# Value tiles two places behind the key tiles in place of three, in the projection stretch of a fused attention kernel

## The chip, the cores and the metric

The kernel runs on one core of one Trainium2 chip. The core has TensorE (PE, matrix products), VectorE (DVE), ScalarE (ACT), GpSimd (POOL) and SyncE (SP, which here only issues DMA). The metric is the device time of one execution in microseconds, lower is better. The profile is one more execution; its span is measured inside its time.

## What the reference computes

The input `x` has 32 batches of 32 tokens with 512 features. Three layers follow one another, each added to its input: a small conditional network with a two-pass state-space mixer, grouped-query attention over a paged cache followed by a feed-forward layer with a router. Only the attention's beginning matters here:

```
q = einsum('bsd,ed->bse', x, Wq).reshape(bsz, seqlen, 32, 128)
k = einsum('bsd,ed->bse', x, Wk).reshape(bsz, seqlen, 8, 128)
v = einsum('bsd,ed->bse', x, Wv).reshape(bsz, seqlen, 8, 128)
q = _rope(_rmsnorm(q, q_norm_w), pos)
k = _rope(_rmsnorm(k, k_norm_w), pos)
k_all = concatenate([kc, k], axis=1)     # kc, vc: 16 pages of 32 rows from the cache
v_all = concatenate([vc, v], axis=1)
```

## The kernel before

All engines run programs of their own and meet at semaphores. The work is staged: conditional network and mixer (to about 179 us of the span), keys and values (to about 284), queries (to about 480), attention over 256 units (to about 1010), output projection, feed-forward. The change lies in the second stage.

**Tiles.** Keys and values have 1024 tokens by 1024 columns each. A tile is 128 tokens by 512 columns, so there are 16 key tiles k0 to k15 and 16 value tiles v0 to v15; tiles 0 to 7 use the first half of the weight (512 columns), 8 to 15 the second. Numbers are kept as a high and a low 16-bit half, so TensorE makes a tile of 12 matmuls (`project`, L1816). The list `KV_ORDER` names the order of the 32 tiles, and five engines go through this list, each with its own share per tile. Tile number `at` goes to PSUM bank `at % 4`, so its matmuls wait until the tile four places earlier has been read (`bank_read`).

**A key tile n.** ScalarE squares it (L884, L886), then takes the root for tile n-1 (`key_rms`, L891) and copies the transposed tile n-2 (`key_high`, L896). VectorE applies the rotation (L1390, L1393), sums squares (L1397), inverts for n-1 (L1401) and makes the low half of n-2 (L1406). POOL adds the two parts of the rotation of n (L651) and scales tile n-1 (`scale_key`, L645). TensorE, behind the matmuls of k(n), transposes the scaled tile n-2 with four transposes (`turn_heads`, L1830). The last two, tiles 14 and 15, are transposed behind v14 and v15:

```
                if kind == "k" and n >= 2:
                    turn_heads(n - 2, n - 2, s_kn)
                elif kind == "v" and n >= 14:
                    turn_heads(n, n, s_kn)
```

**A value tile n.** ScalarE copies the high half (`value_high`, L926), VectorE the low half (`value_low`, L1411), and SyncE stores both (L487). There are four buffers, so the copy of tile n waits for the store of tile n-4:

```
                if n >= 4:
                    act.wait_ge(s_vst[n % 4], 16 * (n // 4))
```

**What else is in the queues.** With each key tile and each even value tile goes one chunk of the value cache, which is split into halves: ScalarE copies the high half (`cache_high`, L913), issues the load of the chunk after next but one (L903) and the store of the chunk before (L908), both behind POOL's low half of the chunk before (`cache_low`, L638). Weights are loaded by SyncE into two landing buffers (L461) and split by ScalarE (`split_weights`, high half, L803) and VectorE (low half, L1246). The second key weight is split once k7 has used the first, ahead of k8; the second value weight behind v7; the first query weight behind k15. The code puts these splits behind the ScalarE and VectorE work of v5, v7 and k15.

SyncE first runs a loop that checks the page numbers. It has issued the first two weights before it. Then it issues the second key and value weights (1 MB each, at 206.23 and 206.70 us), and then, in a loop over the value tiles, their stores; in that loop it loads two more weights behind tiles 8 and 10, and stores the first keys behind tile 13. The key stores share the `stage` buffers with the squares of the query tiles that follow.

Of the kernel before, what the change touches and what calls it, by code (L numbers as in the profile page):

```python
# [62 lines left out]
def columns(pack):  # L63
# [27 lines left out]
WSCALE = 256.0  # L91
QTURNS = 4
WSLOTS = [(name, n) for n in range(2) for name in ("wkT", "wvT")] + [("wqT", n) for n in range(HK)]
KV_ORDER = [("k", 0), ("k", 1), ("k", 2)] + [t for n in range(5) for t in (("v", n), ("k", n + 3))] + \
    [("v", 5), ("v", 6), ("v", 7), ("k", 8), ("k", 9), ("k", 10)] + [t for n in range(8, 13) for t in (("v", n), ("k", n + 3))] + \
    [("v", 13), ("v", 14), ("v", 15)]
K_AT = [KV_ORDER.index(("k", n)) for n in range(KTILES)]
V_AT = [KV_ORDER.index(("v", n)) for n in range(VTILES)]
UNITS = B * HK
# [11 lines left out]
def encoder_attention_memory(nc, t):  # L111
    with ExitStack() as ctx:
# [485 lines left out]
        def _(pool):  # L598
# [32 lines left out]
            for n in range(2 * KC):  # L631
                h, k = n // KC, n % KC
# [3 lines left out]
            def cache_low(c):  # L636
                pool.wait_ge(s_vch, c + 1)
                pool.tensor_tensor(vcut[c % OUT16][:, 1, :], vland[c % LAND], vcut[c % OUT16][:, 0, :],  # L638
                                   ALU.subtract).then_inc(s_vcl, 1)

            def scale_key(n):
                pool.wait_ge(s_kr2, n + 1)
                pool.wait_ge(s_add, n + 1)
                x = heads(ab[:, n % 4, 0, :])
                pool.tensor_tensor(x, x, bc(kms[:, n, :], 2, [P, REP, D]), ALU.mult).then_inc(s_kn, 1)  # L645

            chunk = 0
            for kind, n in KV_ORDER:
                if kind == "k":
                    pool.wait_ge(s_ab, n + 1)  # L650
                    pool.tensor_tensor(ab[:, n % 4, 0, :], ab[:, n % 4, 0, :], ab[:, n % 4, 1, :], ALU.add).then_inc(s_add, 1)  # L651
                    if n >= 1:
                        scale_key(n - 1)
                elif n == 13:
                    scale_key(KTILES - 1)
                if kind == "k" or n % 2 == 0:
                    cache_low(chunk)
                    chunk += 1
# [92 lines left out]
        def _(act):  # L751
# [46 lines left out]
            def split_weights(n, par):  # L798

                par %= 2  # L800
                act.wait_ge(s_w[par], 8 * n + 16 - 8 * par)
                after(act, s_pj, [0, 0, K_AT[7] + 1, V_AT[7] + 1, K_AT[15] + 1][n] if n < 5 else WTILES * (n - 1))
                act.activation(w16[:, par, 0], wland[:, par], ACT.Copy, scale=WSCALE).then_inc(s_wh, 1)  # L803
# [71 lines left out]
            for n in range(2 * KC):  # L875
                h, k = n // KC, n % KC
# [4 lines left out]
            def squares(out, at, sums):  # L881

                for r in range(2):
                    act.activation(out[:, D * r:D * r + D], bank(at % 4)[:, D * r:D * r + D], ACT.Square, scale=1 / WSCALE,  # L884
                                   accum_out=sums[:, r:r + 1]).then_inc(s_sq, 1)
                act.activation(out[:, 2 * D:], bank(at % 4)[:, 2 * D:], ACT.Square, scale=1 / WSCALE).then_inc(s_sq, 1)  # L886

            def key_rms(n):
                act.wait_ge(s_red, n + 1)
                act.wait_ge(s_sq, 3 * n + 3)  # L890
                act.activation(kms[:, n, :], kms[:, n, :], ACT.Sqrt, bias=eps_qk[:, :], scale=1.0 / D).then_inc(s_kr1, 1)  # L891

            def key_high(n):
                c, h, m = n // TILES, n // 4 % 2, n % 4
                act.wait_ge(s_turn, n + 1)
                act.activation(ko16[h][:, 4 * m:4 * m + 4, 0, 4 * c:4 * c + 4, :], turned_heads(n), ACT.Copy).then_inc(s_eh, 1)  # L896
# [13 lines left out]
            def cache_high(c):  # L910
                act.wait_ge(s_land[c % LAND], 16 * (c // LAND) + 16)
                after(act, s_vout[c % OUT16], 16 * (c // OUT16))
                act.activation(vcut[c % OUT16][:, 0, :], vland[c % LAND], ACT.Copy).then_inc(s_vch, 1)  # L913
                if c + 3 < CHUNKS:
                    cache_load(c + 3)
                if c >= 1:
                    cache_store(c - 1)
# [4 lines left out]
            def value_high(n):  # L922
                act.wait_ge(s_pj, V_AT[n] + 1)
                if n >= 4:
                    act.wait_ge(s_vst[n % 4], 16 * (n // 4))
                act.activation(vo16[n % 4][:, 0], bank(V_AT[n] % 4), ACT.Copy, scale=1 / WSCALE).then_inc(s_vh, 1)  # L926

            chunk = 0
            for kind, n in KV_ORDER:
                if kind == "k":  # L930
                    act.wait_ge(s_pj, K_AT[n] + 1)
                    if n >= 2:
                        act.wait_ge(s_red, n - 1)
                    squares(ksq[n % 2], K_AT[n], kms[:, n, :])
                    if n >= 1:
                        key_rms(n - 1)
                    if n >= 2:
                        key_high(n - 2)
                    if n == 15:
                        split_weights(4, 0)  # L940
                else:
                    value_high(n)
                    if n == 13:
                        key_rms(KTILES - 1)
                    elif n == 5:
                        split_weights(2, 0)
                    elif n == 7:
                        split_weights(3, 1)
                if kind == "k" or n % 2 == 0:
                    cache_high(chunk)  # L950
                    chunk += 1
# [182 lines left out]
        def _(dve):  # L1134
# [107 lines left out]
            def split_weights(n, par):  # L1242

                par %= 2
                dve.wait_ge(s_wh, n + 1)
                dve.scalar_tensor_tensor(out=w16[:, par, 1], in0=wland[:, par], scalar=WSCALE, in1=w16[:, par, 0],  # L1246
                                         op0=ALU.mult, op1=ALU.subtract).then_inc(s_wl, 1)
# [126 lines left out]
            for n in range(2 * KC):  # L1374
                h, k = n // KC, n % KC
# [10 lines left out]
            def rotate(n, at, tab):  # L1386

                m, x, out = n % TILES, heads(bank(at % 4)), [heads(ab[:, n % 4, c, :]) for c in range(2)]
                at = tabs[:, tab, D * m:D * m + D]
                dve.tensor_tensor(out[0], x, bc(at, 1, [P, REP, D]), ALU.mult)  # L1390
                for lo in (0, 64):
                    at = tabs[:, tab + 1, D * m + lo:D * m + lo + 64]
                    ins = dve.tensor_tensor(out[1][:, :, lo:lo + 64], x[:, :, 64 - lo:D - lo], bc(at, 1, [P, REP, 64]), ALU.mult)  # L1393
                ins.then_inc(s_ab, 1)

            def sum_squares(src, sums):
                dve.tensor_reduce(sums[:, 2:4], src[:, 2 * D:].rearrange("p (r d) -> p r d", d=D), AXX, ALU.add).then_inc(s_red, 1)  # L1397

            def inverse_rms(n):
                dve.wait_ge(s_kr1, n + 1)  # L1400
                dve.reciprocal(kms[:, n, :], kms[:, n, :]).then_inc(s_kr2, 1)  # L1401

            def key_low(n):
                c, h, m = n // TILES, n // 4 % 2, n % 4
                dve.wait_ge(s_eh, n + 1)
                dve.tensor_tensor(ko16[h][:, 4 * m:4 * m + 4, 1, 4 * c:4 * c + 4, :], turned_heads(n),  # L1406
                                  ko16[h][:, 4 * m:4 * m + 4, 0, 4 * c:4 * c + 4, :], ALU.subtract).then_inc(s_po, 1)
# [5 lines left out]

            for kind, n in KV_ORDER:
                if kind == "k":
                    dve.wait_ge(s_sq, 3 * n + 3)
                    if n >= 4:
                        dve.wait_ge(s_turn, n - 3)
                    rotate(n, K_AT[n], 2)
                    sum_squares(ksq[n % 2], kms[:, n, :])  # L1420
                    if n >= 1:
                        inverse_rms(n - 1)
                    if n >= 2:
                        key_low(n - 2)
                    if n == 15:
                        split_weights(4, 0)
                else:
                    value_low(n)
                    if n == 13:
                        inverse_rms(KTILES - 1)  # L1430
                    elif n == 5:
                        split_weights(2, 0)
                    elif n == 7:
                        split_weights(3, 1)
# [23 lines left out]
            for at in range(QTURNS * QTILES):  # L1458
                n, slot = at % QTILES, 4 + at // WTILES
# [167 lines left out]
        def _(pe):  # L1627
# [210 lines left out]
            def bank_read(at):  # L1838

                kind, n = KV_ORDER[at]  # L1840
                pe.wait_ge(s_ab if kind == "k" else s_ve, n + 1)
# [300 lines left out]
```

## Time and profile before

| | us |
|---|---|
| time before, median of 3 runs (lowest to highest) | 1242.76 (1242.14 to 1244.89) |
| the profiled execution's own time | 1242.43 |
| its span in the profile | 1240.6 |
| TensorE busy in the span | 1175.4 (95%) |
| VectorE busy | 851.3 (69%) |
| ScalarE busy | 743.4 (60%) |
| POOL busy | 661.0 (53%) |
| mean granted TensorE clock | 0.978 of full |

The profile gives for each engine how long it was busy and, for each idle stretch, what ended it. Times in the timeline count from the start of the span. The own time is 1.8 us above the span; a difference in the span is a difference in the time.

### The profile page before, as it was taken

What the parts mean: (1) busy time and instruction counts of PE and PEld (TensorE: products, weight loads), DVE (VectorE), ACT (ScalarE), POOL (GpSimd) and SP (SyncE); (2) the same over time, 40 slices, a digit from 0 to 9 for tenths busy, and PEclk for the clock granted to TensorE, in tenths of its full rate; (3) what the DMA queues carried; (4) which work ended last, traced back from release to release, by engine and by line L of the source; (5) the groups of instructions that cost most, each with busy time, mean ns of one, the idle gap of its engine ahead of it and who ended that gap; (6) DMA issues with size and microseconds to landing.
All of it is one profiled execution on the core that took longest, in us unless ns stands there. A gap on an engine that the chain in (4) does not pass through costs nothing.

```text
span 1240.6 us, 32581 instructions
## 1 busy us (share of the span) xinstructions
PE 1175.4 (95%) x9539; PEld 762.8 (61%) x9539; DVE 851.3 (69%) x1880; ACT 743.4 (60%) x1701; POOL 661.0 (53%) x1097
## 2 busy tenths in 40 slices
PE   9988888899999997999999999999999989999995
PEld 3446454444555553788888888888888864444442
DVE  4585764656788888788888888888888865232335
ACT  3555554555676654778777777787777764222124
POOL 4400036665588847677787777777777820000030
PEclk9989998999999998999999999999999999999996
DMA  6200015579677635787777887877787879643001
GB/s 188 88 1 1 0 34 179 199 241 308 192 216 225 203 91 152 201 222 207 208 207 211 211 211 203 215 212 208 208 208 209 207 215 315 183 137 104 1 1 68
DMA packets 153309, 207.55 MB, mean 167 GB/s; under 512 B 16673, under 2 KB 107169, under 8 KB 152994
## 3 DMA queue, kind: packets, MB, share of 16 engines
q1 hardware_dynamic: 134706, 180.96, 52.9%
q10 hardware_dynamic: 18544, 25.86, 6.4%
q8 instruction: 30, 0.49, 0.2%
q14 instruction: 29, 0.24, 0.1%
HBM read 154.33 MB, written 52.43 MB: 167 GB/s over the span
## 4 chain that ended last, share of the span: by engine, by line
PE 79%; POOL 6%; DVE 4%; issue 4%; ACT 3%; DMA 2%; POOLq 1%; ACTq 0%; DVEq 0%; SPq 0%
PE psum L1893 14%; PE psum L1922 13%; PE psum L1973 13%; PE psum L1816 11%; PE psum L1907 9%; PE psum L1925 2%; PE psum L1830 2%; PE psum L1905 2%; POOL KT L638 1%; PE psum L1655 1%; PE psum L1647 1%; POOL ab L651 1%; PE psum L1719 1%; PE psum L1895 1%; PE psum L1735 1%
## 5 line engine op out<-in xcount | busy, mean ns | idle before, releaser
L1816 PE MATMUL psum<-w,x 128*128 128x512 f16 x1152 | 264.1, 382 | 4.7 <-POOL x L635 1.9
L1494 DVE CUSTOM_DVE_ANT_0 prob<-psum,mask,nrow 128x544 f32<-128x544 f32 x256 | 199.4, 780 | 88.2 <-PE psum L1895 85.5
L702 POOL TENSOR_SCALAR prob<-prob,ri 128x544 f32<-128x544 f32 x256 | 185.0, 723 | 105.5 <-DVE ri L1501 96.2
L1037 ACT ACTIVATE phi<-psum 128x512 f16<-128x512 f32 (+1 forms) x256 | 166.2, 650 | 105.6 <-PE psum L1907 105.5
L1893 PE MATMUL psum<-kring,q 128*128 128x512 f16 x768 | 222.9, 381 | 5.8 <-DMA q<-q_s 2.9
L1922 PE MATMUL psum<-phi,vring 128*128 128x128 f16 x2048 | 206.7, 219 | 1.7 <-DVE plo L1507 1.7
L1507 DVE TENSOR_TENSOR plo<-psum,phi 128x512 f16<-128x512 f32 (+1 forms) x256 | 193.8, 757 | 13.3 <-ACT phi L1037 5.0
L1029 ACT ACTIVATE prob<-prob,mx 128x544 f32<-128x544 f32 x256 | 192.0, 750 | 12.0 <-DVE mx L1494 5.4
L667 POOL COPY kring<-KT 128x256 f32 x512 | 189.1, 401 | 13.7 <-issue 6.1
L1816 PEld LDWEIGHTS psum<-w,x 128*128 128x128 f16 x1152 | 113.3, 98 | 126.2 <-issue 9.4
L1922 PE MATMUL psum<-plo,vring 128*128 128x128 f16 x1024 | 184.7, 219 | 0.0
L1973 PE MATMUL psum<-wo,o 128*128 128x512 f16 x768 | 166.9, 379 | 2.7 <-DVE o L1550 2.7
L1922 PEld LDWEIGHTS psum<-phi,vring 128*128 128x128 f16 x2048 | 168.2, 98 | 1.9 <-ACT phi L1037 1.9
L1907 PE MATMUL psum<-pkb,prob 128*128 128x128 f32 x1024 | 158.4, 277 | 1.1 <-POOL prob L702 1.1
L1895 PE MATMUL psum<-kring,q 128*128 128x32 f16 x768 | 137.2, 179 | 0.0
L1973 PEld LDWEIGHTS psum<-wo,o 128*128 128x128 f16 x768 | 75.1, 98 | 91.9 <-issue 2.9
L1907 PEld LDWEIGHTS psum<-pkb,prob 128*128 128x128 f32 x1024 | 114.3, 141 | 16.5 <-POOL prob L702 1.7
L1893 PEld LDWEIGHTS psum<-kring,q 128*128 128x128 f16 x768 | 75.0, 98 | 69.6 <-issue 4.1
L672 POOL TENSOR_TENSOR ab<-ab 128x512 f32<-128x512 f32 x64 | 81.3, 1270 | 57.3 <-DVE ab L1393 56.4
L747 POOL TENSOR_TENSOR x2T<-x2T,hT 128x4096 f32<-128x4096 f32 x1 | 9.3, 9319 | 181.2 <-DVE hT L1562 181.2
L1922 PEld LDWEIGHTS psum<-plo,vring 128*128 128x128 f16 x1024 | 100.2, 98 | 1.4
L1390 DVE TENSOR_TENSOR ab<-psum,tabs 128x512 f32<-128x512 f32 x80 | 55.2, 690 | 66.1 <-ACT stage L886 33.3
(286 smaller groups left out, 1891.6 us busy)
## 6 DMA issues: line engine op xcount, KB each, us to landing
vring<-vc_s SPq DMA_DIRECT2D x512, 128.0 KB, 3.0
q_s<-stage SPq DMA_DIRECT2D x16, 1024.0 KB, 5.6
o_s<-oring SPq DMA_DIRECT2D x32, 512.0 KB, 2.6
q<-q_s SPq DMA_DIRECT2D x31, 512.0 KB, 3.3
oland<-o_s SPq DMA_DIRECT2D x8, 1792.0 KB, 11.6
KT<-in_vc ACTq DMA_DIRECT2D x32, 256.0 KB, 3.5
vc_s<-KT ACTq DMA_DIRECT2D x32, 256.0 KB, 4.3
wland<-in_wqT SPq DMA_DIRECT2D x8, 1024.0 KB, 8.9
```

The lines of the kernel that those rows point to most:

```text
L667: pool.tensor_copy(kring[:, par, n, :], KT[:, ds(page * (HK * S), HK * S)]).then_inc(s_kc, 1)
L702: pool.tensor_scalar(prob[:, slot, :], prob[:, slot, :], ri[:, slot:slot + 1], PSCALE, ALU.mult, ALU.mult).then_inc(s_pn, 1)
L1029: act.activation(prob[:, slot, :], prob[:, slot, :], ACT.Exp, bias=mx[:, slot:slot + 1], scale=-1.0, accum_out=rs[:, slot:slot + 1]).then_ ...
L1037: act.activation(phi[:, half, LC * u:LC * u + LC + P * u], turned(u), ACT.Copy).then_inc(s_ph, 1)
L1494: dve.tensor_tensor_reduce(out=prob[:, slot, :], in0=score(k), in1=mask[:, k // 8 % 2, :], scale=nrow[:, k // 8 % 2, group(k):group(k) + 1 ...
L1507: dve.tensor_tensor(plo[:, half, at], turned(u), phi[:, half, at], ALU.subtract).then_inc(s_pl, 1)
L1816: mm = pe.matmul(out, lhsT=lhsT, rhs=rhs, start=(k == 0 and a + b == 0), stop=(k == KC - 1 and a == 1))
L1893: pe.matmul(s[:, 0:LC].rearrange("p (a c) -> p a c", c=S), lhsT=q, rhs=kring16[:, par, 0:NPP, l, S * g:S * g + S], start=m == 0, stop=m == 2)
L1895: mm = pe.matmul(s[:, LC:LK], lhsT=q, rhs=kring16[:, par, NPP, l, S * g:S * g + S], start=m == 0, stop=m == 2)
L1907: mm = pe.transpose(bank(4 + u)[:, P * c:P * c + P], prob[:, slot, P * c:P * c + P], G("ident"))
L1922: pe.matmul(o, lhsT=vring[:, par, c, l, D * g:D * g + D], rhs=part[:, half, at], start=(c == 0 and l == 0 and part is phi), stop=False)
L1973: mm = pe.matmul(bank(m), lhsT=o16[:, par, a, r, P * m:P * m + P], rhs=wo16[:, par, b, r, :], start=first and par + r + n == 0, stop=last ...
```

## The change

The order of the 32 tiles. Before, three key tiles stand at the head of each half and a value tile follows three places of n behind its key; after, two and two. The work of the last key (its root, its inverse and its scaling) moves from v13 to v14, and the split of the second key weight from v5 to v6, on ScalarE and VectorE; POOL scales the last key in v14.

Order before: k0 k1 k2 v0 k3 v1 k4 v2 k5 v3 k6 v4 k7 v5 v6 v7, k8 k9 k10 v8 k11 v9 k12 v10 k13 v11 k14 v12 k15 v13 v14 v15.

Order after: k0 k1 v0 k2 v1 k3 v2 k4 v3 k5 v4 k6 v5 k7 v6 v7, k8 k9 v8 k10 v9 k11 v10 k12 v11 k13 v12 k14 v13 k15 v14 v15.

```
-KV_ORDER = [("k", 0), ("k", 1), ("k", 2)] + [t for n in range(5) for t in (("v", n), ("k", n + 3))] + \
-    [("v", 5), ("v", 6), ("v", 7), ("k", 8), ("k", 9), ("k", 10)] + [t for n in range(8, 13) for t in (("v", n), ("k", n + 3))] + \
-    [("v", 13), ("v", 14), ("v", 15)]
+KV_ORDER = [("k", 0), ("k", 1)] + [t for n in range(6) for t in (("v", n), ("k", n + 2))] + \
+    [("v", 6), ("v", 7), ("k", 8), ("k", 9)] + [t for n in range(8, 14) for t in (("v", n), ("k", n + 2))] + [("v", 14), ("v", 15)]
@@ POOL
-                elif n == 13:
+                elif n == 14:
                     scale_key(KTILES - 1)
@@ ScalarE
                     value_high(n)
-                    if n == 13:
+                    if n == 14:
                         key_rms(KTILES - 1)
-                    elif n == 5:
+                    elif n == 6:
                         split_weights(2, 0)
                     elif n == 7:
                         split_weights(3, 1)
@@ VectorE
                     value_low(n)
-                    if n == 13:
+                    if n == 14:
                         inverse_rms(KTILES - 1)
-                    elif n == 5:
+                    elif n == 6:
                         split_weights(2, 0)
                     elif n == 7:
                         split_weights(3, 1)
```

## Rows read from the trace of the kernel before

**Rows 1.** The page, busy time of TensorE: us, share of the span, instructions.
```profile
PE 1175.4 (95%) x9539; PEld 762.8 (61%) x9539; DVE 851.3 (69%) x1880; ACT 743.4 (60%) x1701; POOL 661.0 (53%) x1097
```

**Rows 2.** Timeline of TensorE: start, length, engine, line, operation, count, idle time before.
```profile
179.66 7.07 PE L1816 MATMUL psum<-w,x 128*128 128x512 f16 x32
189.77 1.12 PE L1830 MATMUL psum<-pkb,ab 128*128 128x128 f32 x4 [3.05 <-POOL ab L645]
190.68 7.92 PE L1816 MATMUL psum<-w,x 128*128 128x512 f16 x24
...
198.88 5.34 PE L1816 MATMUL psum<-w,x 128*128 128x512 f16 x24
...
221.42 0.60 PE L1830 MATMUL psum<-pkb,ab 128*128 128x128 f32 x4
221.85 7.93 PE L1816 MATMUL psum<-w,x 128*128 128x512 f16 x36
231.32 2.75 PE L1816 MATMUL psum<-w,x 128*128 128x512 f16 x12 [1.53 <-issue]
...
238.79 0.66 PE L1830 MATMUL psum<-pkb,ab 128*128 128x128 f32 x4 [1.69 <-POOL ab L645]
...
270.77 0.60 PE L1830 MATMUL psum<-pkb,ab 128*128 128x128 f32 x4
...
278.60 0.66 PE L1830 MATMUL psum<-pkb,ab 128*128 128x128 f32 x4 [2.05 <-POOL ab L645]
...
292.10 0.66 PE L1830 MATMUL psum<-pkb,ab 128*128 128x128 f32 x4 [0.60 <-POOL ab L672]
```

**Rows 3.** Granted clock: stretches (us, busy time per engine, PEclk, DMA, GB/s), one TensorE start.
```profile
189.00:189.50 0.50, 0.00 (x0) 0.56 0.90 330
...
195.50:196.00 0.50, 0.50 (x3) 0.61 0.00 0
...
495.57 0.61 PE L1893 MATMUL psum<-kring,q 128*128 128x512 f16 x1 [2.87 <-DMA q<-q_s]
...
498.00:500.00 2.00, 2.00 (x12) 1.11 (x10) 1.11 (x5) 1.43 (x3) 1.56 (x4) 0.58 1.05 244
```

**Rows 4.** Timelines of POOL, ScalarE and VectorE around the fourth value copy.
```profile
188.68 1.04 POOL L645 TENSOR_TENSOR ab<-ab,kms 128x512 f32<-128x512 f32 x1
...
226.91 1.05 POOL L645 TENSOR_TENSOR ab<-ab,kms 128x512 f32<-128x512 f32 x1
...
204.26 0.28 ACT L884 ACTIVATE vo<-psum 128x128 f32<-128x128 f32 x1 [1.99 <-PE psum L1816]
...
220.91 0.60 ACT L926 ACTIVATE KT<-psum 128x512 f16<-128x512 f32 x1 [0.42 <-DMA vn_s<-KT]
222.21 0.63 ACT L913 ACTIVATE KT<-KT 128x512 f16<-128x512 f32 x1 [0.70 <-DMA vc_s<-KT]
...
223.32 0.28 ACT L884 ACTIVATE vo<-psum 128x128 f32<-128x128 f32 x1 [0.48 <-issue]
...
226.33 1.90 ACT L803 ACTIVATE w<-wland 128x2048 f16<-128x2048 f32 x1
...
228.26 2.96 DVE L1246 SCALAR_TENSOR_TENSOR w<-wland,w 128x2048 f16<-128x2048 f32 x1 [1.07 <-ACT w L803]
```

**Rows 5.** DMA issued at 207.2 to 207.3 us (count, KB, us to landing); the stretch to its landing.
```profile
vn_s<-KT SPq DMA_DIRECT2D x1, 256.0 KB, 13.3
...
206.23:220.60 14.37, 14.08 (x70) 6.75 (x69) 7.28 (x18) 6.02 (x20) 10.17 (x10) 1.00 0.95 315
```

**Rows 6.** Timelines of ScalarE, VectorE and POOL at the end of the stretch.
```profile
271.86 0.28 ACT L884 ACTIVATE vo<-psum 128x128 f32<-128x128 f32 x1 [2.36 <-PE psum L1816]
...
288.41 0.28 ACT L884 ACTIVATE stage<-psum 128x128 f32<-128x128 f32 x1 [3.15 <-DMA k_s<-stage]
...
275.26 2.38 DVE L1246 SCALAR_TENSOR_TENSOR w<-wland,w 128x2048 f16<-128x2048 f32 x1
...
275.46 3.09 POOL L645 TENSOR_TENSOR ab<-ab,kms 128x512 f32<-128x512 f32 x1
```

## The prediction, written before the changed kernel ran

> **What bounds the kernel now.** I read the page first: TensorE is busy 95% of the span [rows 1], so a tile order can only pay or cost where TensorE stands still. The table of waits names POOL's scaled keys for most of TensorE's idle time between 176 and 300 us, the stretch of the key and value tiles. The timeline of TensorE says where [rows 2]. I call the four transposes of key tile n T(n). T(0) starts at 189.77 after 3.05 us idle. T(7) starts at 238.79 after 1.69, T(14) at 278.60 after 2.05; the tile k8 starts 1.53 late at 231.32. Nearly all else runs back to back: three tiles from 221.85 take 7.93 where two from 198.88 take 5.34, so a tile is 2.59 us, and a T adds 0.43 (221.42 to 221.85). ScalarE begins 0.2 after a key tile ends (198.88 + 5.18 = 204.06 to 204.26 [rows 4]). Behind the stretch TensorE is nearly gapless until the attention, so a shift of the last tile is a shift of the end.
>
> The clock has to be read beside the gaps [rows 3]. Its level fell to half, 1.2 GHz, at about 189.2, while TensorE stood idle ahead of T(0), and was back at 2.4 GHz at about 195.8, some 6 us after TensorE began again. It was also at half for about 4 us behind the idle time that ended at 495.57. Behind the 2.05 us ahead of T(14) it was full, for T(14) is 0.66 long and T(0) 1.12 [rows 2]. At half clock two tiles took 7.92 in place of 5.34 [rows 2]: a fall costs about 2.6 us, and 0.4 on the transposes.
>
> **The change, part by part.** No instruction is added or removed: tiles, transposes, copies and transfers are the same in number and shape. Only their order moves, and with it what stands ahead of what in each queue. So the sum is made of four places.
>
> *The opening.* Before, k0 k1 k2 end at 186.7 and T(0) waits for POOL, whose scaling of k0 starts at 188.68 and takes 1.04 [rows 4]. That scaling stands behind work on k0 and k1 only, which keeps its place. With v0 in front of k2 four tiles end at about 189.3, so T(0) still starts at 189.77 but after 0.5 idle, and the clock should stay full. T(1) would come about 1.1 late, at 196.6, because ScalarE's two issues behind POOL's second cache chunk now stand ahead of its squares of k2 (about 191.9, and the scaled key is ready 4.6 later, the distance from 223.32 to 227.96 in [rows 4]). T(2) is then done at 202.7 with eight tiles behind it; before, the seventh ends at 204.06 and the eighth 0.43 + 2.59 later, at 207.1. That is 4.4 us ahead, 2.6 of it clock (between 1.8, if the clock falls anyway, and 5.4 without the late T(1)).
>
> *The copy of v4.* Here the lead should be lost. The fourth value copy reuses a buffer, and waits for the store of v0. That store is issued at 207.27, as soon as SyncE is out of its loop, behind 2 MB of weights, and takes 13.3 us [rows 5]; ScalarE's copy of v4 starts at 220.91 and its row names this store [rows 4]. SyncE's loop is not touched, so this time is a fixed point. What changes is what stands behind it. Before, the squares of k6 were done ahead of v4; after, v4 precedes k6 on ScalarE, so k6, v5, k7, v6 and the weight split all queue behind the store. Without a wait, the last tile of k7 ends at 202.7 + 5.61 + 5.61 + 5.18 = 219.1, and T(5) needs the scaled k5, which POOL makes behind the sum of k6. Bytes ahead of the store shrink a little: about 0.5 MB of ScalarE's transfers (a load and a store, 256 KB each) go out before 206, and at the 315 GB/s of this stretch [rows 5] that is 1.6 us. I take half: the copy of v4 starts at 220.1 (219.3 to 220.9). The Trainium skill, "DMA: Bandwidth & Descriptors", section "Queues, rings and completion order", says that each DMA engine goes round robin between the queue rows that have work. By it ScalarE's empty row leaves the whole share to SyncE's, the full 1.6 us, and the sum below would be 0.8 less; the trace of before can't show that.
>
> From there ScalarE needs 0.5 for the copy and 1.1 for the cache chunk and its two issues (222.21 to 223.32 [rows 4]) to the squares of k6, 221.7; the scaled k5 comes 4.64 later and T(5) at 226.4. TensorE has stood idle for 7.3 us, more than in any gap that lost the clock. T(5) then takes 0.9 and v6 between 2.6 and 5.2: ends 229.5 at full clock, 232.5 at half; I take 232.0 for a clock that returns between 4 and 6 us after the start.
>
> *The weight split ahead of k8.* Before, it stands behind the copy of v5 and two tiles cover it; after, behind the copy of v6 and one tile covers it. From the end of v6: 0.2 to the copy, 0.5 for it, 1.93 for the high half (226.33 to 228.26), 2.96 for VectorE's low half [rows 4], 0.1 to TensorE: 5.7, less v7's 2.59: 3.1 idle where 1.53 was. k8 starts at 232.0 + 5.7 = 237.7. T(7) keeps its distance of 7.47 (231.32 to 238.79), since k8, T(6), k9 are the same in both and the third split again ends with the squares of k8: 245.2, against 238.79, with the same 18 tiles done. **Middle, opening included: +6.4 us.** Without any fall of the clock +3.9 (+3.1 with the store 0.8 earlier); with a second fall in the 3.1 us ahead of k8 up to +9.0.
>
> *The end.* k8 to k15 run at the same pace, but k15 is now tile 30 of 32 in place of 29, so it ends 2.59 later relative to T(7), and one tile less remains. T(14) waits for the scaled k14, made behind the sum of k15. Before, k15 ended at 270.77, its squares began 1.09 later because ScalarE still held issues of v12, and T(14) followed the squares by 6.74 [rows 2, 6]. After, odd v13 has no chunk, the squares come 0.2 after the end of k15, T(14) 6.96 after it, where it was 7.83. So +2.59 - 0.87 = +1.7. The idle time is 6.96 - 0.43 - 2.59 = 3.9 where it was 2.05, longer than the one that lost the clock at 189: +2.6 (bounds 0 and 2.6). Against it stands a wait that goes: the first key store is issued behind the low half of v13, now ahead of k15, so it no longer holds ScalarE at 288.41 [rows 6], and the 0.60 idle ahead of 292.10 [rows 2] should go: -0.6. **End: +3.7, +1.1 without the clock.**
>
> *Sum.* 6.4 + 3.7 = +10.1 us on the profiled execution's own 1242.43: 1252.5. The median of the runs is 0.33 above that, so about 1252.8.
>
> **Rivals.**
> *A: the waits as said, the clock untouched.* The trace has gaps of 2 us that cost nothing; against it stand the gaps here, 7.3, 3.1 and 3.9. 3.9 + 1.1 = +5.0: 1247.8.
> *B: faster or no change: the copy of v4 is not held.* If the store of v0 landed before 212.8 (219.1 - 6.3), T(5) would not wait. The lead of 4.4 stays, k8 starts at 222.15 + 5.7 = 227.85, T(7) at 235.3, -3.5; with the end -3.5 + 1.1 = -2.4, 1240.4 (1242.9 if the clock falls at T(14)). Against it: 2 MB at 315 GB/s from about 207 are not through before 213.3, and the store lies behind them. Each microsecond that it lands before 220.1 gives one back. The skill's section named above also says that completion isn't in order of issue; that would be this case, and the row of 13.3 us speaks against it.
> *C: the scaled k14 isn't slowed.* POOL's scaling took 3.09 in place of 1.04 because VectorE's split, started 0.20 earlier, ran beside it until 277.64 [rows 6]. Were POOL first, T(14) would come 2.05 earlier, the gap would be 1.9 and the clock safe: end 1.7 - 2.05 - 0.6 = -0.9, total +5.5, 1248.3. The Trainium skill, "SBUF — State Buffer", section "SBUF: two separate sides", has the port pair of the two as an exclusive lock that goes to whoever starts first; the distances to the squares of k15 don't change, so I hold it unlikely.
> *D: more falls.* A second fall ahead of k8: +2.6, 1255.4.
>
> **How the numbers follow.** My forecast, one fall in the middle and one at the end, 0.40; D 0.20; A 0.15; C 0.08; B 0.12; something else, also slower, 0.05. The point is the likeliest, 1252.8. The likeliest one's own range is 1250 to 1254.5. The slower cases reach from 1246.5 (A with an early store) to 1256.5 (D with a late one): 1246.5 to 1256.5 leaves out B and a little of the rest. A measurement can tell 0.2%, 2.5 us, from no change: slower by more than that 0.88, within it 0.07 and faster 0.05, the last two from B.
>
> **What would show it.** T(0) at 189.8 with under 1 us idle ahead and full clock behind it; ScalarE's copy of v4 preceded by a wait of some 9 us for the store of v0; T(5) near 226.4 after 7 us idle, released by POOL; half clock in v6; k8 near 237.7; T(14) after nearly 4 us idle; the first query transposes with none. The prediction is wrong if that copy starts before 213, if the clock is full in v6 and v15, or if key tiles elsewhere, where order and pace are kept, start to wait.

## The result: 0.42% slower, half of the predicted step

| | before | after |
|---|---|---|
| median of the timed runs, us (lowest to highest) | 1244.74 (1240.17 to 1245.75) | 1248.51 (1247.01 to 1252.77) |
| ratio to before, 95% interval | 1 | 1.0042 (1.0025 to 1.0060) |
| profiled execution, us | 1242.43 | 1248.06 |
| its span, us | 1240.6 | 1246.2 |
| mean granted clock | 0.978 | 0.975 |

The change makes the kernel slower. The ratio is +5.2 us on 1242.8 (its interval is 3.1 to 7.5), the two medians differ by 3.8, the two profiled executions by 5.6; the forecast was +10.1. The time, 1248.5, lies in the range and below the likeliest case's own range of 1250 to 1254.5. That it lies in the range is in part luck: the median of the kernel before came out 2.0 us higher here than the 1242.76 from which the forecast counted. On that base a step of 3.8 would have ended at 1246.5, the range's lower edge, and one of 5.2 at 1248.0.

The timeline of TensorE after the change, to be read against [rows 2]. Its lines carry numbers one lower than before (L1815 and L1829 for L1816 and L1830).

```profile
178.10 10.52 PE L1815 MATMUL psum<-w,x 128*128 128x512 f16 x48
189.09 0.66 PE L1829 MATMUL psum<-pkb,ab 128*128 128x128 f32 x4 [0.47 <-POOL ab L644]
189.58 5.34 PE L1815 MATMUL psum<-w,x 128*128 128x512 f16 x24
195.89 0.66 PE L1829 MATMUL psum<-pkb,ab 128*128 128x128 f32 x4 [0.96 <-POOL ab L644]
...
223.12 1.11 PE L1829 MATMUL psum<-pkb,ab 128*128 128x128 f32 x4 [4.55 <-POOL ab L644]
...
233.80 2.75 PE L1815 MATMUL psum<-w,x 128*128 128x512 f16 x12 [2.27 <-issue]
...
241.26 0.66 PE L1829 MATMUL psum<-pkb,ab 128*128 128x128 f32 x4 [1.69 <-POOL ab L644]
...
282.45 0.66 PE L1829 MATMUL psum<-pkb,ab 128*128 128x128 f32 x4 [3.20 <-POOL ab L644]
282.95 4.44 PE L1815 MATMUL psum<-w,x 128*128 128x512 f16 x12
289.11 7.93 PE L1815 MATMUL psum<-w,x 128*128 128x512 f16 x36 [1.28 <-DVE KT L1410]
```

Read it from the top. T(0) stands after 0.47 us idle where it was 3.05, and the two tiles behind it take 5.34 in place of 7.92: the opening gained what was said. T(5), at 223.12, is the new gap of 4.55; k8 waits 2.27 (1.53 before); T(14) waits 3.20 (2.05 before), and v15 behind it takes 4.44 where a tile at full clock shows 2.75.

The cause of the gap ahead of T(5) is a few rows earlier, on ScalarE and POOL:

```profile
217.31 0.60 ACT L925 ACTIVATE KT<-psum 128x512 f16<-128x512 f32 x1 [7.85 <-DMA vn_s<-KT]
217.81 0.62 ACT L912 ACTIVATE KT<-KT 128x512 f16<-128x512 f32 x1
218.45 0.28 ACT L883 ACTIVATE vo<-psum 128x128 f32<-128x128 f32 x1
...
220.81 1.26 POOL L650 TENSOR_TENSOR ab<-ab 128x512 f32<-128x512 f32 x1 [1.15 <-DVE ab L1392]
222.03 1.04 POOL L644 TENSOR_TENSOR ab<-ab,kms 128x512 f32<-128x512 f32 x1
```

ScalarE was idle for 7.85 us ahead of the copy of v4, and the store of v0 ended this. About 0.8 of it v4 itself needed (TensorE had begun v4 at 207.61, so it was done at about 210.2); the other 7 are the store's. The squares of k6 come 1.14 behind it, and the scaled k5 is ready at 223.07, 4.62 behind the squares; T(5) starts 0.05 later. The store itself, in the list of DMA issues from 205 to 210 us (count, KB, median us to landing; the first of these four stores was issued at 206.68 and took 10.5):

```profile
wland<-in_wkT SPq DMA_DIRECT2D x1, 1024.0 KB, 5.1
wland<-in_wvT SPq DMA_DIRECT2D x1, 1024.0 KB, 10.2
vn_s<-KT SPq DMA_DIRECT2D x4, 256.0 KB, 10.7
```

The granted clock in steps of 2 us (busy time and count of TensorE, then the clock, DMA share, GB/s):

```profile
220.00:222.00 2.00, 0.00 (x0) 0.89 0.95 300
222.00:224.00 2.00, 0.88 (x4) 0.50 0.72 249
224.00:226.00 2.00, 2.00 (x7) 0.50 0.26 74
226.00:228.00 2.00, 2.00 (x6) 0.50 0.54 193
228.00:230.00 2.00, 2.00 (x10) 0.90 0.00 0
280.00:282.00 2.00, 0.00 (x0) 1.00 1.00 293
282.00:284.00 2.00, 1.55 (x7) 0.75 1.08 388
284.00:286.00 2.00, 2.00 (x6) 0.50 1.08 374
286.00:288.00 2.00, 1.82 (x10) 0.90 0.39 137
```

Two falls, one late in the idle time ahead of T(5), one around T(14), and none ahead of k8. The fall that [rows 3] show ahead of T(0) is gone: the level is 1.00 from 189 to 193 us.

### The profile page after: what moved, and what is told of

Same layout as the page of the kernel before. It is cut to its first block, busy times and chain, and to the rows that moved or that the text cites. A ratio compares the mean times of both kernels' runs of the same rounds, so it can differ in the third digit from the quotient of the medians.

```text
span 1246.2 us, 32581 instructions
## 1 busy us (share of the span) xinstructions
PE 1178.8 (95%) x9539; PEld 763.7 (61%) x9539; DVE 852.5 (68%) x1880; ACT 742.8 (60%) x1701; POOL 658.7 (53%) x1097
## 4 chain that ended last, share of the span: by engine, by line
PE 71%; SPq 11%; issue 8%; POOL 4%; DMA 2%; DVE 2%; ACT 1%; POOLq 1%; ACTq 0%; DVEq 0%
PE psum L1892 14%; PE psum L1921 13%; PE psum L1972 13%; PE psum L1815 12%; PE psum L1906 9%; SPq L466 9%; PE psum L1924 2%; PE psum L1829 2%; PE psum L1904 2%; POOL KT L637 1%; PE psum L1894 1%; SPq L420 1%; DMA vn_s<-KT 1%; POOL ab L650 1%; POOL ab L644 1%
## 5 line engine op out<-in xcount | busy, mean ns | idle before, releaser
L1815 PE MATMUL psum<-w,x 128*128 128x512 f16 x1152 | 265.4, 383 | 3.7 <-issue 2.3
L1815 PEld LDWEIGHTS psum<-w,x 128*128 128x128 f16 x1152 | 113.6, 99 | 126.2 <-issue 8.6
```

The source lines that it names most:

```text
L1815: mm = pe.matmul(out, lhsT=lhsT, rhs=rhs, start=(k == 0 and a + b == 0), stop=(k == KC - 1 and a == 1))
```

## The experiments

Each trace was read for the same three times: S, the start of the first matmul of k0; T(7); Q, the start of the first query tile. The four columns of times, in us, come from one profiled execution of each kernel; the ratio comes from its timed runs (7 for after, 9 to 12 for the others).

| kernel | S | T(7) - S | T(7) to Q | Q to end of span | ratio, 95% interval |
|---|---|---|---|---|---|
| before | 178.79 | 60.00 | 44.78 | 957.0 | 1 |
| after | 178.10 | 63.16 | 47.85 | 957.1 | 1.0042 (1.0025 to 1.0060) |
| e1, first half only | 182.13 | 58.57 | 44.76 | 957.2 | 1.0032 (1.0017 to 1.0048) |
| e2, second half only | 181.80 | 59.31 | 46.16 | 956.6 | 1.0006 (0.9990 to 1.0023) |
| e3, after, stores first | 178.68 | 57.96 | 45.34 | 957.3 | 1.0009 (0.9985 to 1.0034) |
| e4, after, kept busy | 182.63 | 59.75 | 46.17 | 961.0 | 1.0032 (1.0017 to 1.0047) |
| e5, before, stores first | 180.23 | 60.42 | 46.15 | 957.0 | 1.0018 (0.9994 to 1.0041) |
| e6, before, kept busy | 181.33 | 56.59 | 44.75 | 958.8 | 0.9968 (0.9947 to 0.9990) |
| e7, after, late split | 178.48 | 62.64 | 44.12 | 957.4 | 1.0014 (0.9989 to 1.0040) |
| e8, several | 181.81 | 57.74 | 44.04 | 960.8 | 1.0003 (0.9983 to 1.0023) |
| e9, after, eight buffers | 181.69 | 57.80 | 49.10 | 957.7 | 1.0000 (0.9984 to 1.0016) |
| e10, before, kept busy, late split | 178.81 | 56.66 | 42.71 | 960.8 | 0.9986 (0.9971 to 1.0000) |
| e11, e9 with late split | 193.46 | 56.35 | 44.12 | 959.2 | 0.9993 (0.9972 to 1.0013) |
| e12, e10 with eight buffers | 178.84 | 57.93 | 44.41 | 959.8 | 0.9989 (0.9974 to 1.0005) |

**e1 and e2: the halves apart.** e1 has the new order for tiles 0 to 7 and the old one for 8 to 15, with the last key's work at v13; e2 the reverse.

Shortened, the two lists are:

```
e1: KV_ORDER = [k0 k1] + [v(n) k(n+2) for n in 0..5] + [v6 v7 k8 k9 k10] + [v(n) k(n+3) for n in 8..12] + [v13 v14 v15]
e2: KV_ORDER = [k0 k1 k2] + [v(n) k(n+3) for n in 0..4] + [v5 v6 v7 k8 k9] + [v(n) k(n+2) for n in 8..13] + [v14 v15]
```

> The new order in the first half of the list only (k8 to k15 as before). My theory: the loss up to T(7) is the same as with the whole change (from the first matmul of k0 to T(7) 63.2 us, where it was 60.0 before and 63.2 after), and the end is as before (T(14) behind about 2 us idle, v15 at full clock): about +3.2 us on the kernel before. Rival: the loss comes from the end alone, and this kernel is as fast as before.

> The new order in the second half only (k0 to k7 and v0 to v7 as before). My theory: up to T(7) as before (60.0 us), T(14) behind about 3.2 us idle, half clock in v15, no idle time ahead of the first query transposes: about +2.3 us on the kernel before (1.4 to T(14), 1.7 for the clock, 0.8 given back at the query transposes). Rival: the end is worth nothing because what is lost at T(14) is given back by the earlier key store.

Measured: e1 +0.32%, 4.0 us, with 1247.12; e2 +0.06% with 1245.12, an interval that holds no change as well as +2.8 us. The first half carries most of the loss. The trace of e1 adds something that no theory had. Its stage began at 182.13, 3.3 us later than before's, the clock having fallen at another place ahead of it (0.50 from 48 to 54 us, where before's was 1.00), and there the new first half took 58.57 us to T(7), less than before's 60.00. The store landed at 217.6 all the same, so the copy of v4 waited 4.14 and T(5) only 0.84:

```profile
217.62 0.60 ACT L926 ACTIVATE KT<-psum 128x512 f16<-128x512 f32 x1 [4.14 <-DMA vn_s<-KT]
```
```profile
182.13 10.52 PE L1816 MATMUL psum<-w,x 128*128 128x512 f16 x48
...
223.44 0.66 PE L1830 MATMUL psum<-pkb,ab 128*128 128x128 f32 x4 [0.84 <-POOL ab L645]
231.55 4.44 PE L1816 MATMUL psum<-w,x 128*128 128x512 f16 x12 [2.27 <-issue]
...
240.70 0.66 PE L1830 MATMUL psum<-pkb,ab 128*128 128x128 f32 x4 [1.69 <-POOL ab L645]
```

The store does not go with the start of the stage: in the eleven traces that keep SyncE's order it is issued at 206.2 to 207.3, though S runs from 178.1 to 193.5. With the hold in place T(7) of the new order falls at 240.7 to 241.3 in after, e1 and e7, though S runs from 178.1 to 182.1 (and at 242.4 in e4, whose edit delays it, as shown below). The old order's T(7) goes with S in before, e2 and e5. So in these traces the loss is smaller where the stage begins later. e1's trace is of the fastest of its 11 runs (1244.64, against a median of 1247.12), and what the stage cost in the others isn't shown. The clock's fall was ahead of k8 here (4.44 for that tile), not ahead of T(5).

**e3 and e5: the stores first.** SyncE issues the loads of the third and fourth weight behind the stores of v0, v1 and v2, in place of ahead of all.

```
-            for n in range(2, 4):
-                load_weights(n)
...
+                if n == 2:
+                    load_weights(2)
+                    load_weights(3)
```

> The changed kernel, with SyncE issuing the stores of v0 to v2 ahead of the two weights (nothing else moved). My theory: ScalarE's copy of v4 is no longer held, T(5) comes right behind k7 with no idle time, the clock stays full, k8 waits some 3 us for its weights; from k0 to T(7) 56.5 us in place of 63.2, and about 1 us faster than the kernel before. Rival: the hold only passes to the next transfer, the store of a cache chunk (ScalarE's chunk copy in k6), because the 2 MB are still ahead of it: T(5) idle by 2 us or more, 60 us to T(7) and no better than the kernel before.

> The kernel before, with SyncE issuing the stores of v0 to v2 ahead of the two weights. My theory: the old order hardly depends on that store (0.42 us of waiting), its k8 waits behind the store of a cache chunk, which stays behind the weights: k0 to T(7) 59 to 60 us and no difference in the time beyond 0.1%. Rival: the hold costs the old order as well, and this gains as much as the same edit gave the new order (3 us or more to T(7)).

Measured: e3 +0.09%, 1244.83; e5 +0.18%, 1247.79. In e3 the gap ahead of T(5) is 0.30 us and T(7) comes 57.96 behind S, 5.2 earlier than in after and 1.5 later than the 56.5 expected: the clock fell in the 2.35 us ahead of k8 (that tile took 4.26). The hold of the copy of v4 by the store is what made the gap ahead of T(5). On the old order (e5) the same edit brings nothing that can be measured: k8's wait goes from 1.53 to 0.38, and T(7)'s from 1.69 to 4.57, with half clock behind it.

e3 shows one thing more. In it POOL's scaling of k14 came first, by 0.16 us, and was not slowed:

```profile
274.70 1.04 POOL L645 TENSOR_TENSOR ab<-ab,kms 128x512 f32<-128x512 f32 x1
275.70 3.20 POOL L638 TENSOR_TENSOR KT<-KT 128x512 f16<-128x512 f32 x1
```
```profile
274.86 3.03 DVE L1246 SCALAR_TENSOR_TENSOR w<-wland,w 128x2048 f16<-128x2048 f32 x1 [0.48 <-ACT w L803]
```

In after it was the reverse, POOL 0.17 behind VectorE, and the scaling took three times as long:

```profile
279.30 3.10 POOL L644 TENSOR_TENSOR ab<-ab,kms 128x512 f32<-128x512 f32 x1
```
```profile
279.13 2.38 DVE L1245 SCALAR_TENSOR_TENSOR w<-wland,w 128x2048 f16<-128x2048 f32 x1
```

**e4 and e6: TensorE kept busy in the gaps.** Matmuls whose results nobody reads are put where TensorE had stood idle: in e4 36 of them ahead of T(5) and 24 ahead of T(14) of the new order, in e6 24 ahead of T(0) of the old one. Nothing else is edited.

```
e4, in turn_heads:
+                if at in {5: 36, 14: 24}:
+                    after(pe, s_po, at - 3)
+                    keep_busy(4 + n % 4, {5: 36, 14: 24}[at])
                 pe.wait_ge(ready, at + 1)
e6, in turn_heads:
+                if at in {0: 24}:
+                    pe.wait_ge(s_x2, 2 * KC)
+                    keep_busy(4 + n % 4, 24)
                 pe.wait_ge(ready, at + 1)
```

> The changed kernel, with 36 small matmuls into the free bank while TensorE waits ahead of T(5), and 24 ahead of T(14); the results of these are not used. All waits stay. My theory: the clock stays at 2.4 GHz, v6 and v7 take 5.3 in place of 7.5 and v15 2.75 in place of 4.44; T(7) 61 us behind k0 in place of 63.2; in all 4 us faster than the changed kernel, 1.6 slower than before. Rival: the clock costs nothing, since the weight split and the waits set the times anyway: same as the changed kernel.

> The kernel before, with 24 small matmuls into a free bank while TensorE waits ahead of T(0); their results are not used. My theory: T(0) stays at its time, the two tiles behind it take 5.3 in place of 7.9, T(5) comes 2.6 us earlier, but the gain is gone by k8 and T(7), because ScalarE's queue is held to a transfer that ends at a fixed time: T(7) within 1 us of 239 to 241, same time as before. Rival: what the clock costs in the opening is paid in full, T(7) and the end come 2.6 us earlier.

e4 measured 1.0032, not the 4 us below after that was expected. It is no clean test of what the clock costs, for its 36 matmuls outlasted the gap. The stage began at 182.63 here, so the gap was shorter than the 4.55 us they were sized for. They ran from 222.94; the scaled k5 was ready at 224.26, and T(5) started only behind the last of them, 2.6 us later:

```profile
222.94 4.09 PE L1633 MATMUL psum<-ones 128*128 128x256 f16 x36
223.22 1.04 POOL L644 TENSOR_TENSOR ab<-ab,kms 128x512 f32<-128x512 f32 x1
226.87 0.60 PE L1832 MATMUL psum<-pkb,ab 128*128 128x128 f32 x4
```

The clock did stay full in v6, k8 and v15. From S to Q the trace took 105.92 us against after's 111.01, but e1, without such matmuls and from nearly the same S, reached T(7) 1.2 us sooner (58.57 against 59.75). Besides, 3.9 us more came behind Q. About half of these is seen in the windows of 5 us around the start of the output projection, in e4 and then in after (22 matmuls against 12, at 25 in 5 us):

```profile
1020.00:1025.00 5.00, 1.72 (x28) 1.00 0.13 53
1025.00:1030.00 5.00, 3.87 (x12) 0.66 0.64 221
```
```profile
1020.00:1025.00 5.00, 1.72 (x28) 1.00 0.32 128
1025.00:1030.00 5.00, 4.61 (x22) 1.00 0.60 199
```

The same pause, 1.72 us of work in 5, cost e4 its clock and after nothing. e6, e8, e10 and e12 show a fall there too, and the other nine traces none; these five are among the six with the longest time from Q to the end (958.8 us and more; the others show 956.6 to 957.7). All four kernels with added matmuls are among the five. Why is open: the added matmuls stand 800 us ahead of it, and e8 has none. Whether the full clock in v6 and v15 shows in the median of e4 stays open as well, since the intervals of e4 and after overlap.

e6 overturned a theory of mine: that the 2.6 us of clock in the opening would be gone again by T(7) in the old order. They were not. T(7) came 56.59 behind S in place of 60.00, and the kernel ran at 0.9968 (0.9947 to 0.9990), 1241.10, the only one whose whole interval lies below the kernel before. Two later kernels with the same matmuls (e10 and e12) repeat the shorter way to T(7), 56.66 and 57.93, with 0.9986 and 0.9989, so the size of the gain is less sure than its presence in the traces:

```profile
181.33 7.93 PE L1816 MATMUL psum<-w,x 128*128 128x512 f16 x36 [1.84 <-POOL x L635]
189.10 2.78 PE L1634 MATMUL psum<-ones 128*128 128x256 f16 x24
192.31 0.66 PE L1833 MATMUL psum<-pkb,ab 128*128 128x128 f32 x4 [0.43 <-POOL ab L645]
192.81 5.34 PE L1816 MATMUL psum<-w,x 128*128 128x512 f16 x24
```

T(0) does not come earlier here (10.98 behind S, as before's 189.77 - 178.79 = 10.98); only the clock is kept.

**e7: the first query weight split later.** On the new order, VectorE's low half of that split moves from the work of k15 to behind the inverse of the last key, at v14.

```
                     if n == 14:
                         inverse_rms(KTILES - 1)
+                        split_weights(4, 0)
...
-                    if n == 15:
-                        split_weights(4, 0)
```

> The changed kernel, with VectorE's low half of the first query weight moved from k15 to v14, so that it starts behind POOL's scaling of k14. Nothing else moved. My theory: that scaling takes 1.04 us in place of 3.10, T(14) idles 1.1 in place of 3.2, the clock stays full in v15 (2.75 in place of 4.44): T(7) to the first query tile 44.1 us in place of 47.9, and about 3.5 us faster than the changed kernel. Rival: VectorE's work is not what slows POOL; the scaling takes 3.1 wherever the split stands, and the split now comes too late for the query tile.

Measured: 1.0014. The scaling of k14 takes 1.04 us, T(14) waits 1.69 in place of 3.20, its clock stays full, and T(7) to Q is 44.12 in place of 47.85: 3.7 us less. The time is 3.5 us below after's by the ratios, as expected, but the two intervals overlap.

```profile
279.18 1.04 POOL L644 TENSOR_TENSOR ab<-ab,kms 128x512 f32<-128x512 f32 x1
281.29 3.09 POOL L644 TENSOR_TENSOR ab<-ab,kms 128x512 f32<-128x512 f32 x1
```

It is now the scaling of k15 that meets VectorE's split (3.09), and it costs 0.92 us ahead of T(15). The first half, untouched, loses as in after: 62.64.

**e8: what seemed best.** New order in the first half, old one in the second; stores first; the second key weight split with k7 in place of v6; VectorE's query split late.

> What the runs point to, together: the new order in the first half, the old in the second, the stores of v0 to v2 ahead of the weights, the split of the second key weight behind k7 in place of v6, and VectorE's low half of the first query weight one place behind k15 (in v13). My theory: no idle time ahead of T(5), at most 1 us ahead of k8, none ahead of T(14): k0 to T(7) 55.5 us (60.0 before), T(7) to the first query tile 42.8 (44.8 before), 6 us faster than the kernel before, less what the stage's start varies by. Rival: the cache chunks' stores behind the weights hold ScalarE until about 219 us in any order, T(7) stays at 237 or later, and the gain is that of the end alone, 2 us.

Measured: 1.0003, no change, where 6 us less was expected. My account of k8's wait was too simple. k8 waits for nothing here, and the idle time stands ahead of T(7) instead, 5.41 us with half clock behind it:

```profile
223.18 7.93 PE L1816 MATMUL psum<-w,x 128*128 128x512 f16 x36
231.39 2.75 PE L1816 MATMUL psum<-w,x 128*128 128x512 f16 x12
...
239.55 1.11 PE L1830 MATMUL psum<-pkb,ab 128*128 128x128 f32 x4 [5.41 <-POOL ab L646]
```

T(7) needs the squares of k8, and ahead of these ScalarE has the split of the second value weight (1.90 us from 231.66), which begins only once v7 has used the first, and VectorE has its half of it (2.29 us from 233.60) ahead of its own work on k8. A k8 that starts earlier doesn't move them.

**e9 to e12: eight value buffers, and sums of edits.** e9 takes the hold away in another way than e3, with room in place of order; the order of SyncE's queue is untouched. VectorE's low half and SyncE's store take the same new index, which the cut leaves out. e11 is e9 with e7's edit. e10 is e6 with e7's edit at v13, and e12 is e10 with the eight buffers.

```
-        vo16 = [... for n in range(4)]
+        vo16 = [... for n in range(8)]
-                if n >= 4:
+                if n >= 8:
                     act.wait_ge(s_vst[n % 4], 16 * (n // 4))
-                act.activation(vo16[n % 4][:, 0]
+                act.activation(vo16[n % 8][:, 0]
```

> The changed kernel with eight buffers for the value halves in place of four, so that the copies of v4 to v7 wait for no store; SyncE's order is untouched. My theory: the hold ahead of T(5) is that wait and nothing else; T(5) idles under 0.5 us (4.55 in the changed kernel), a short wait for a chunk's store stays, k0 to T(7) is about 58 us (63.2), as with the stores ahead of the weights (57.96). Rival: the transfers as such are late, ScalarE is held to 217 us by the chunk's store, T(5) idles 2 us or more.

> The kernel before, with the 24 small matmuls ahead of T(0) (as in the run where TensorE is kept busy in the old order) and with VectorE's low half of the first query weight moved from k15 to v13. My theory, after that run: the opening's clock is paid in full (k0 to T(7) 56.6 us in place of 60.0) and the scaling of k14 takes 1.04 us, T(14) no longer idles (2.05 before), T(7) to the first query tile 43 in place of 44.8: in all 5 us faster than the kernel before. Rival: the earlier gain was the chance of where the stage began, and this kernel is within 1 us of before.

> The changed kernel with eight value buffers and with VectorE's low half of the first query weight moved from k15 to v14: both of its losses treated. My theory: k0 to T(7) 58 us, T(7) to the first query tile 44.1 (47.9 in the changed kernel), no faster than the kernel before by more than 3 us. Rival: the new order's opening lead of 4 us now comes through, 5 us or more faster than before.

> The run e10 with eight value buffers as well. My theory: the old order waits little for value stores, so the buffers add nothing, within 1 us of the run without them. Rival: ScalarE reaches k7 earlier and k8 starts a microsecond earlier.

Measured: e9 1.0000, e10 0.9986, e11 0.9993, e12 0.9989, with medians of 1244.11, 1241.40, 1241.94 and 1241.46 against 1243.41. In e9's trace the wait of the value copies for stores is gone from the table of waits, T(5) waits 0.46, and T(7) is 57.80 behind S, though the clock fell ahead of k8. Its end still has the wait and the clock loss of the new order:

```profile
222.62 0.66 PE L1829 MATMUL psum<-pkb,ab 128*128 128x128 f32 x4 [0.46 <-POOL ab L644]
...
230.72 4.05 PE L1815 MATMUL psum<-w,x 128*128 128x512 f16 x12 [2.27 <-issue]
...
280.69 1.11 PE L1829 MATMUL psum<-pkb,ab 128*128 128x128 f32 x4 [3.16 <-POOL ab L644]
281.60 5.24 PE L1815 MATMUL psum<-w,x 128*128 128x512 f16 x12
```

e9's interval and after's don't meet (0.9984 to 1.0016, 1.0025 to 1.0060): lifting the hold is enough to take away the loss that can be measured. The same split goes through all kernels with the new first half. Where the store still holds v4 (after, e1, e4, e7) the ratios are 1.0042, 1.0032, 1.0032 and 1.0014, a mean of 1.0030; where it doesn't (e3, e8, e9, e11), 1.0009, 1.0003, 1.0000 and 0.9993, a mean of 1.0001. In the old order the copy of v4 stands behind the squares of k6, so a late store held nothing that TensorE needed soon. Single kernels are less sharply parted than these means: the intervals of e3 and after overlap, and so do those of e7 and e9. The sums of edits show no gain beyond that of their best part. e10 was expected 5 us faster; its trace has this from S to Q (99.37 against 104.78), but 3.8 more behind Q, and its ratio stands for 1.7 us. e10 and e12 are not told apart from e6, and hardly or not from the kernel before. e11's trace began its stage 11 to 15 us later than the others, before any of its edits acts; its S to Q of 100.47 is nevertheless near e10's 99.37.

No version of the new order is measurably faster than the kernel before. The one kernel that is has the old order with 24 matmuls ahead of T(0) (e6), by 0.1 to 0.5%.

## Why the prediction was right in its direction and double in size

**The opening.** Right. T(0) after 0.47 us (0.5 said) at full clock, T(1) at 195.89 (196.6 said, from a start 0.69 later). The lead at that point was real; e6 shows for the old order that the clock kept there still counts at T(7).

**The copy of v4.** The mechanism was right and is shown by e3 and e9, each of which takes the hold away. Its size was off, and this is the largest miss. I let the store of v0 land at 220.1, with bounds of 219.3 and 220.9; it landed at 217.2, outside both. SyncE came out of its loop 0.5 us earlier (206.17 for the second weight against 206.70), and the store then took 10.5 us in place of the 13.3 of [rows 5]. I had counted 0.5 MB of ScalarE's transfers as relief and taken half of it, 0.8 us; the relief was 3.4.

What failed here is that I called this landing a fixed point. Only its issue is nearly one (206.2 to 207.3). The store's time went with what ScalarE itself issued beside it. Counting ScalarE's transfers of 256 KB issued between 203.5 and 212 us in the eleven traces that keep SyncE's order, the store of v0 took:

| ScalarE's transfers | the store of v0, us |
|---|---|
| 2 (after, e2, e7) | 9.8 to 10.5 |
| 4 (e1, e4, e10, e11, e12) | 11.0 to 12.1 |
| 6 (before, e6, e9) | 12.1 to 13.3 |

Before issued three pairs of load and store there, the last two at 210.03 to 211.78. After issued one, at 207.91 and 208.34: ScalarE was then held by the very store, and issued nothing until 217.42. So two pairs, 1 MB, were gone where I had counted one; at 315 GB/s that is an estimate of 3.3 us, and the trace gave 2.8 of transfer time. The table compares traces, in a window chosen after they were seen; no edit changed these transfers alone, so this cause is likely, not shown. It holds for either order: the old one has landings from 216.9 to 220.6 (e2, before), the new one from 216.8 to 220.1 (e7, e9). By the Trainium skill, "DMA: Bandwidth & Descriptors", section "Queues, rings and completion order", each DMA engine goes round robin between the queue rows that have work, so what ScalarE's row doesn't send is left to SyncE's. By that rule I had worked out 1.6 us for one pair as an estimate; the table agrees, its means (10.1, 11.6 and 12.8) rising by 1.5 and 1.3 per pair.

From the landing on the steps held: 1.14 us to the squares (1.6 said), 4.62 to the scaled key (4.64 said), half clock behind the gap. The gap was 4.55 in place of 7.3. k8 waited 2.27 in place of 3.1: I had taken 2.96 us for VectorE's half of the split from [rows 4], where it began inside an operation of POOL (L638, 1.16 us from 227.91); after, POOL was idle when it began and it took 2.29. T(7) came 7.46 behind k8 (7.47 said). Together the middle cost 2.5 us on the span's own scale (241.26 against 238.79), 3.2 counted from S, where 6.4 was said.

**The end.** T(14) waited 3.20 in place of 3.9, and the clock cost 1.7 (4.44 against 2.75) in place of 2.6; the wait ahead of the first query transposes went, as said. T(7) to Q grew by 3.07, of which 0.6 came back there and a little more by the last query tile, whose transposes stand at 486.99 against 482.31: +4.68, so the end made +2.2 in place of +3.7. Another 0.9 came in between there and the attention (501.13 against [rows 3]'s 495.57), in waits that I hadn't looked at: 2.5 + 2.2 + 0.9 = 5.6, the difference of the two spans.

**What I hadn't thought of** is that one profile fixes neither S nor the landing. I took both from one execution and made a point of their difference. In e1's trace the same first half, begun 4.0 us later, lost nothing against before within the stage. How much this moves the median isn't shown. The miss against +10.1 doesn't need it: 3.9 of it is in the middle and 1.5 in the end of after's own trace, and 0.9 came in behind.

**The rivals.** B, no hold: not this case, but the kernels e3 and e9 are it. They give 1.0009 and 1.0000, no change, where B said 2.4 us faster. B had priced a fall at T(14), with no change left (1242.9), and e9 has that one; it left out the fall ahead of k8, which both have (4.26 and 4.05 us for that tile). A, the clock untouched, gave 1247.8, near the measured time for the wrong reason: both falls are in the trace, and the waits were shorter. C, the scaling not slowed: not in after, but real, as e3 shows, where 0.16 us the other way round decide it. These traces agree within 0.15 us with the rule of the Trainium skill that I held against it ("SBUF — State Buffer", section "SBUF: two separate sides": who starts first has the port pair for the whole instruction). In after VectorE starts first and runs from 279.13 to 281.51, and POOL's 3.10 us end one bare scaling of 1.04 later (282.40 against 282.55); in e3 POOL's scaling ends at 275.74, VectorE's 3.03 us end 2.15 behind that (alone it took 2.29, ahead of k8 in after), and POOL's next operation, begun at 275.70 in between, ends 1.01 behind VectorE. So the one that starts second waits and then runs at its own pace, in either direction. Which of two starts 0.2 us apart comes first was less settled than I took it to be. D, a second fall ahead of k8: not in after; e1, e3 and e9 had one there, and none ahead of T(5).

## What to carry to other kernels

When an order is moved, look for the buffer whose reuse waits on a transfer, and ask what now stands behind the waiting instruction: here the same late store was harmless where the copy stood behind the squares of k6, and cost about 4 us where it stood ahead of them. Such a hold is a difference of two times, one transfer's landing and one stage's start; take both from more than one execution before making a number of it, and count what the waiting engine itself no longer sends meanwhile. An idle stretch that one edit removes must be followed to the next instruction that waits on the same engines (k8 to T(7) here) before its length is counted as gain.

## What the runs showed that I had not expected

A pause of the same length costs the clock in one execution and not in the next. Ahead of T(14) 3.22 us idle in e2 left v15 at 2.75 us, 3.20 in after made it 4.44, 3.16 in e9 made it 5.24. The level and the idle time ahead of it are in the rows; what decides between these three I can't say from them.

```profile
282.31 0.66 PE L1829 MATMUL psum<-pkb,ab 128*128 128x128 f32 x4 [3.22 <-POOL ab L644]
282.80 2.75 PE L1815 MATMUL psum<-w,x 128*128 128x512 f16 x12
```

Those are e2's; after's and e9's stand above. The end of the mixer moves as well, from 178.1 to 182.6 us (and 193.5 in e11) between kernels that are alike up to there. Such shifts of 2 to 4 us are as large as each term of the sum here, and with 7 to 12 runs a kernel the intervals stay at 0.15 to 0.25% on either side: single terms could be read in the traces, but only the hold of v4 and the filled gap of e6 show in the times.
